# Front and attention stages written out, and the query and key pieces split by ScalarE and VectorE instead of GpSimd

### What is the reference?

```python
h = einsum('bhid,oi,od->bho', x, weighted_sum, weight)   # 16 x 512 x 256
h = concatenate([h, txt], axis=1)                        # 16 x 640 x 256
xn = layernorm(h)
Q, K, V = xn @ Wq.T + bq, xn @ Wk.T + bk, xn @ Wv.T + bv # 16 heads of 16
scores = Q @ K.T / 4                                     # causal, softmax
h = h + (softmax(scores) @ V) @ Wo.T + bo
h = h + ffn(layernorm(h))                                # 16 experts, gated
```

### Which lines change?

Each projected group of 320 columns is now split as it stands in its bank. ScalarE writes the first piece from the bank with the bias added, VectorE writes the remainder from the same bank (bias added, piece subtracted), ScalarE rounds the second piece, VectorE subtracts to the third. The bank is released by the remainder. The factor 0.25 of the queries goes into their weights. ScalarE copies the values out, VectorE no longer does. VectorE normalizes the next sequence after the pieces of this one, and splits the last quarter of the next input between them. GpSimd keeps the power alone. The loops of the front stage and of the attention stage are replaced by all sequences written out.

```diff
@@ front, ScalarE
-                act.wait_ge(part3, 4 * b)
...
+                for n in range(QK):
+                    act.wait_ge(ring_qk, QK * b + n + 1)
+                    nc.scalar.activation(piece(s, n, 0), ring_ps[:, n % 3, 0:HALF], ACT.Identity,
+                                         bias=bias_of(n)).then_inc(qk_high, 1)
+                    if n:
+                        middle(b, s, n - 1)
+                middle(b, s, QK - 1)
+                for t in range(NT):
+                    act.wait_ge(ring_v, NT * b + t + 1)
+                    nc.scalar.copy(v_out[:, s, t], ring_ps[:, (QK + t) % 3, 0:C]).then_inc(v_copied, 1)
+
+            def middle(b, s, n):
+                act.wait_ge(qk_rest, QK * b + n + 1)
+                nc.scalar.copy(piece(s, n, 1), rest[:, n % 4]).then_inc(qk_mid, 1)
@@ front, VectorE
+            def remainder(b, s, n):
+                dve.wait_ge(qk_high, QK * b + n + 1)
+                if QK * b + n >= 4:
+                    dve.wait_ge(qk_low, QK * b + n - 3)
+                nc.vector.scalar_tensor_tensor(out=rest[:, n % 4], in0=ring_ps[:, n % 3, 0:HALF], scalar=bias_of(n),
+                                               in1=piece(s, n, 0), op0=ALU.add, op1=ALU.subtract).then_inc(qk_rest, 1)
+            def low(b, s, n):
+                dve.wait_ge(qk_mid, QK * b + n + 1)
+                nc.vector.tensor_tensor(piece(s, n, 2), rest[:, n % 4], piece(s, n, 1), ALU.subtract).then_inc(qk_low, 1)
...
             def step(b, s, ahead):
                 transposed(b)
                 if ahead >= 1:
-                    norm(b + 1, 1 - s, ahead >= 2)
-                values(b, s)
+                    stats_of(b + 1, 1 - s, NT - 1)
+                    for t in range(NT - 2):
+                        stats_of(b + 1, 1 - s, t)
+                        if ahead >= 2:
+                            split_high(b + 2, s, t)
+                            split_low(b + 2, s, t)
+                    stats_of(b + 1, 1 - s, NT - 2)
+                    variance(b + 1)
+                for n in range(QK):
+                    remainder(b, s, n)
+                    if n == 0 and ahead >= 2:
+                        split_high(b + 2, s, NT - 2)
+                    if n == 1 and ahead >= 2:
+                        split_low(b + 2, s, NT - 2)
+                    if n:
+                        low(b, s, n - 1)
+                low(b, s, QK - 1)
+                if ahead >= 1:
+                    normalize(b + 1, 1 - s)
@@ front, GpSimd
-                for u in range(4):
-                    pool.wait_ge(part1, 4 * b + u + 1)
-                    nc.gpsimd.tensor_tensor(rest[:, u], qk[:, u], pieces[:, s, u, 0], ALU.subtract).then_inc(rest1, 1)
-                for u in range(4):
-                    pool.wait_ge(part2, 4 * b + u + 1)
-                    nc.gpsimd.tensor_tensor(pieces[:, s, u, 2], rest[:, u], pieces[:, s, u, 1], ALU.subtract).then_inc(part3, 1)
@@ front, TensorE
                     if n >= 3:
-                            pe.wait_ge(qk_out, 8 * b + n - 2)
+                        pe.wait_ge(qk_rest, QK * b + n - 2)
@@ front, every engine (here TensorE)
-            for s in range(2):
-                step(s, s, True)
-            with pe.Fori(1, B // 2 - 1) as i:
-                for s in range(2):
-                    step(2 * i + s, s, True)
-            step(B - 2, 0, True)
-            step(B - 1, 1, False)
+            for b in range(B):
+                step(b, b % 2, b + 1 < B)
@@ attention, every engine
-            step(1, 1, True, True, True)
-            with eng.Fori(1, B // 2 - 1) as i:
-                step(2 * i, 0, True, True, True)
-                step(2 * i + 1, 1, True, True, True)
-            step(B - 2, 0, True, True, True)
+            for b in range(1, B - 1):
+                step(b, b % 2, True, True, True)
```

More of the change, by code:

```diff
@@ L73, in front_phase @@
         xt_lo = sb("a_xt_lo", [P, NC, T], F32R)
-        qk = sb("a_qk", [P, 4, T])
-        rest = sb("a_rest", [P, 4, T])
+        rest = sb("a_rest", [P, 4, HALF])
         pieces = sb("a_pieces", [P, 2, 4, PARTS, T], BF16)
@@ L101, in front_phase @@
         ring_qk = sem("a_ring_qk")
-        qk_out = sem("a_qk_out")
+        qk_high = sem("a_qk_high")
+        qk_rest = sem("a_qk_rest")
+        qk_mid = sem("a_qk_mid")
+        qk_low = sem("a_qk_low")
         ring_v = sem("a_ring_v")
         v_copied = sem("a_v_copied")
[L105 to L108, removed]
         h_stored = sem("a_h_stored")
@@ L113, in front_phase @@
         STORES = 2
+        QK = 8
         tok_src = a["x_t"].rearrange("b (k p) t -> b p k t", p=P)
@@ L122, in load_x, with piece, bias_of @@
             sp.dma_start(x_in[:, s], tok_src[b]).then_inc(x_loaded[s], 16)
+        def piece(s, n, k):
+            return pieces[:, s, n // 2, k, n % 2 * HALF:(n % 2 + 1) * HALF]
+        def bias_of(n):
+            return bias_qk[:, n // 4, n // 2 % 2:n // 2 % 2 + 1]
         @block.sync
@@ L149, in step @@
                 sp.dma_start(scratch["h"][b], h[:, s]).then_inc(h_stored, 16)
-                sp.wait_ge(v_copied, NT * (b + 1))
-                sp.dma_start(scratch["v"][b], v_out[:, s]).then_inc(stored, 16)
                 if more:
@@ L156, in step @@
                     sp.dma_start(h[:, s, NT - 1, :], a["txt"][b + 2]).then_inc(txt_loaded[s], 16)
-                sp.wait_ge(part1, 4 * (b + 1))
-                sp.wait_ge(part2, 4 * (b + 1))
-                sp.wait_ge(part3, 4 * (b + 1))
+                sp.wait_ge(qk_high, QK * (b + 1))
+                sp.wait_ge(qk_mid, QK * (b + 1))
+                sp.wait_ge(qk_low, QK * (b + 1))
                 sp.dma_start(scratch["pieces"][b].rearrange("u c p t -> p (u c) t"),
                              pieces[:, s].rearrange("p u c t -> p (u c) t")).then_inc(stored, 16)
-            for s in range(2):
-                step(s, s, True, True)
-            with sp.Fori(1, B // 2 - 2) as i:
-                for s in range(2):
-                    step(2 * i + s, s, True, True)
-            for b in range(B - 4, B):
+                sp.wait_ge(v_copied, NT * (b + 1))
+                sp.dma_start(scratch["v"][b], v_out[:, s]).then_inc(stored, 16)
+            for b in range(B):
                 step(b, b % 2, b + 2 < B, b + 3 < B)
@@ L185, in project @@
             def project(b, s):
-                act.wait_ge(part3, 4 * b)
                 act.wait_ge(out_free, b)
-                for u in range(4):
[L189 to L196, removed]
-                for u in range(4):
-                    act.wait_ge(rest1, 4 * b + u + 1)
-                    nc.scalar.copy(pieces[:, s, u, 1], rest[:, u]).then_inc(part2, 1)
+                for n in range(QK):
[11 more added lines that the diff above has]
+                nc.scalar.copy(piece(s, n, 1), rest[:, n % 4]).then_inc(qk_mid, 1)
             h_out(0, 0)
-            act.wait_ge(w_made, 6)
+            act.wait_ge(w_made, 7)
             def step(b, s, more):
@@ L208, in step @@
                 project(b, s)
-            for s in range(2):
-                step(s, s, True)
-            with act.Fori(1, B // 2 - 1) as i:
-                for s in range(2):
-                    step(2 * i + s, s, True)
-            step(B - 2, 0, True)
-            step(B - 1, 1, False)
+            for b in range(B):
+                step(b, b % 2, b + 1 < B)
         @block.vector
@@ L229, in other_weights, with split_high @@
                 dve.wait_ge(loaded, 16 * 3)
-                nc.vector.tensor_copy(qkv_hi[:], stage_qkv[:]).then_inc(w_made, 1)
+                nc.vector.tensor_scalar(qkv_hi[:, 0], stage_qkv[:, 0], 0.25, None, ALU.mult).then_inc(w_made, 1)
+                nc.vector.tensor_copy(qkv_hi[:, 1:3], stage_qkv[:, 1:3]).then_inc(w_made, 1)
                 nc.vector.tensor_copy(bias_qk[:, 1], bias_in[:, 1]).then_inc(w_made, 1)
                 nc.vector.tensor_scalar(bias_qk[:, 0], bias_in[:, 0], 0.25, None, ALU.mult).then_inc(w_made, 1)
-                dve.wait_ge(w_made, 6)
-                nc.vector.tensor_tensor(qkv_lo[:], stage_qkv[:], qkv_hi[:].bitcast(F32), ALU.subtract).then_inc(w_made, 1)
-            def split(b, s, t):
+                dve.wait_ge(w_made, 7)
+                nc.vector.scalar_tensor_tensor(out=qkv_lo[:, 0], in0=stage_qkv[:, 0], scalar=0.25,
+                                               in1=qkv_hi[:, 0].bitcast(F32), op0=ALU.mult, op1=ALU.subtract).then_inc(w_made, 1)
+                nc.vector.tensor_tensor(qkv_lo[:, 1:3], stage_qkv[:, 1:3], qkv_hi[:, 1:3].bitcast(F32), ALU.subtract)\
+                  .then_inc(w_made, 1)
+            def split_high(b, s, t):
                 rows = slice(t * P, (t + 1) * P)
@@ L241, in split, with split_low @@
                 nc.vector.tensor_copy(x_hi[:, :, rows], x_in[:, s, :, rows]).then_inc(x_high, 1)
+            def split_low(b, s, t):
+                rows = slice(t * P, (t + 1) * P)
                 dve.wait_ge(x_high, 4 * b + t + 1)
```

(49 more changed lines are left out.)

### What does the profiler show before the change?

The page is one execution under the profiler, slowest core; times in us unless marked ns, Lnnn a source line. Parts: engine busy times, 40 slices in busy tenths (PEclk is TensorE's granted clock), DMA queues, the critical chain, the costliest instruction groups (busy, mean ns, idle before and its releaser), DMA issues.

```text
span 3736.2 us, 66193 instructions
## 1 busy us (share of the span) xinstructions
PE 3508.5 (94%) x24532; PEld 2936.9 (79%) x24532; DVE 2865.9 (77%) x6381; ACT 984.1 (26%) x1462; POOL 734.8 (20%) x923
## 2 busy tenths in 40 slices
PE   6888858999999999779999999999999999999998
PEld 6888824555555555479999999999999999999996
DVE  7777667888888888377877887787788778778866
ACT  2444415555555555421001101100110110011011
POOL 2434442323232323220000000000000000000002
PEclk9999958999999999889999999999999999999999
DMA  5555453343433443030000000000000000000000
GB/s 191 187 198 197 144 157 81 93 106 91 101 92 97 95 102 74 30 114 7 22 8 15 22 14 16 15 22 8 15 22 8 22 15 22 8 15 22 1 15 22
DMA packets 99511, 232.02 MB, mean 62 GB/s; under 512 B 13392, under 2 KB 53968, under 8 KB 99216
## 3 DMA queue, kind: packets, MB, share of 16 engines
q1 hardware_dynamic: 99216, 228.00, 20.8%
HBM read 153.59 MB, written 74.38 MB: 61 GB/s over the span
## 4 chain that ended last, share of the span: by engine, by line
PE 53%; DVE 3%; issue 1%; ACT 0%; POOL 0%; DMA 0%; POOLq 0%; DVEq 0%
PE c_q_ps L1531 12%; PE c_q_ps L1533 11%; PE c_q_ps L1532 11%; PE c_y_ps L1589 4%; PE c_y_ps L1590 3%; PE c_y_ps L1591 3%; PE c_y_ps L1566 2%; PE c_y_ps L1561 1%; DVE c_h_res L1505 1%; PE c_x_ps L1551 1%; PE c_x_ps L1552 1%; PE c_x_ps L1553 1%; PE c_x_ps L1611 1%; PE c_x_ps L1610 1%; PE c_x_ps L1600 1%
## 5 line engine op out<-in xcount | busy, mean ns | idle before, releaser
L1531 PE MATMUL c_q_ps<-c_p_hi,c_xt_hi 128*128 128x384 f32 x2560 | 888.1, 347 | 8.4 <-DVE c_qkv_odd L1352 3.8
L1533 PE MATMUL c_q_ps<-c_p_hi,c_xt_lo 128*128 128x384 f32 x2560 | 869.0, 339 | 0.0
L1532 PE MATMUL c_q_ps<-c_p_lo,c_xt_hi 128*128 128x384 f32 x2560 | 866.0, 338 | 0.0
L713 DVE TENSOR_REDUCE b_neg_max<-b_mx_ps 128x1 f32<-128x512 f32 (+3 forms) x1536 | 685.4, 484 | 118.9 <-PE b_mx_ps L814 82.5
L680 ACT ACTIVATE b_ex<-b_st_ps 128x1024 f32<-128x1024 f32 (+1 forms) x512 | 496.8, 971 | 456.7 <-PE b_st_ps L834 446.1
L1531 PEld LDWEIGHTS c_q_ps<-c_p_hi,c_xt_hi 128*128 128x128 f32 x2560 | 485.0, 189 | 43.6 <-issue 10.6
L811 PE MATMUL b_mx_ps<-b_ks,b_qs 96*128 96x512 bf16 (+3 forms) x1536 | 428.3, 317 | 89.2 <-DVE b_consts_bf L706 29.8
L1532 PEld LDWEIGHTS c_q_ps<-c_p_lo,c_xt_hi 128*128 128x128 f32 x2560 | 485.3, 190 | 25.2
L1533 PEld LDWEIGHTS c_q_ps<-c_p_hi,c_xt_lo 128*128 128x128 f32 x2560 | 484.7, 189 | 0.0
L1352 DVE SCALAR_TENSOR_TENSOR c_qkv<-c_q_ps,c_w,c_qkv 128x384 f32<-128x384 f32 x600 | 368.6, 616 | 103.6 <-PE c_q_ps L1533 99.9
L1352 DVE SCALAR_TENSOR_TENSOR c_qkv_odd<-c_q_ps,c_w,c_qkv_odd 128x384 f32<-128x384 f32 x525 | 323.6, 616 | 92.3 <-PE c_q_ps L1533 78.3
(11 more groups left out here) (212 smaller groups left out, 5630.3 us busy)
## 6 DMA issues: line engine op xcount, KB each, us to landing
a_x_in<-x_t SPq DMA_DIRECT2D x16, 2048.0 KB, 9.7
s_pieces<-a_pieces SPq DMA_DIRECT2D x16, 1920.0 KB, 7.5
b_qs<-s_pieces SPq DMA_DIRECT2D x64, 240.0 KB
b_ks<-s_pieces SPq DMA_DIRECT2D x64, 240.0 KB
s_h<-a_h SPq DMA_DIRECT2D x16, 640.0 KB, 10.6
s_v<-a_v_out SPq DMA_DIRECT2D x16, 640.0 KB, 3.4
b_qs<-s_pieces SPq DMA_DIRECT2D x64, 160.0 KB
b_ks<-s_pieces SPq DMA_DIRECT2D x64, 160.0 KB
```

What stands on the lines that cost most here:

```text
L713: last = nc.vector.tensor_reduce(neg_max[:, g % 2, j, to:to + 1], mx_bank[:, unit % 2, col:col + k1 - k0], AX.X, ALU.max, negate=True)
L1531: nc.tensor.matmul(dst, xt_hi[:, s, c, rows], p_hi[:, c, e], start=(c == 0), stop=False)
L1532: nc.tensor.matmul(dst, xt_hi[:, s, c, rows], p_lo[:, c, e], start=False, stop=False)
L1533: last = nc.tensor.matmul(dst, xt_lo[:, s, c, rows], p_hi[:, c, e], start=False, stop=(c == NC - 1))
```

### What were the times without the change?

| what | before |
|---|---|
| median of 3 runs | 3735.42 us (3734.12 to 3737.72) |
| profiled execution, its own time | 3737.91 us |
| span of that execution | 3736.2 us |
| TensorE busy | 3508.5 us, 94% |
| VectorE busy | 2865.9 us, 77% |
| ScalarE busy | 984.1 us, 26% |
| GpSimd busy | 734.8 us, 20% |
| TensorE, 88 to 440 us (front) | 304.0 of 352 us busy, granted clock 0.92 |
| TensorE, 560 to 1540 us (attention) | 930.2 of 980 us busy, granted clock 0.97 |

### What did the forecast say?

The order of work on VectorE was taken to set the front stage's pace. Some 22 us over fifteen sequences, about 5 at the stage's end and 26 from the attention loop made 53: 3735 becomes 3682 us, range 3655 to 3708.

### Did it help?

Change in run time: -2.3%.

The changed kernel takes 3651.1 us (median of 4 runs, 3646.07 to 3653.8), against 3736.22 for the kernel before (4 runs): a ratio of 0.9772, 95% interval 0.976 to 0.9784, about 85 us less. The profiled execution spans 3652.1 us.

The account below looks back on a forecast made before the run.

Parts of the forecast that it names:

- Attention: Attention loop: five returns, each costing 5.2 us by matmuls missing from a 60 us window; written out, 26 us go.
- The end of the front stage: End of front stage: last pieces leave about 5 us after the last value copy; without GpSimd's tail about 5 us saved.
- The single sequence: Front stage, VectorE's chain of 28.2 us per sequence: ends 1 to 2 us shorter, some 22 us over fifteen.
- the hand-offs: Front stage: hand-offs between ScalarE and VectorE cost about 1 us per sequence.
- what follows xn: Front stage: five value copies at 0.42 us, about 2 us per sequence, move from VectorE to ScalarE.
- The xn passes: Front stage, VectorE: five passes at 0.4 us instead of 7.14 us together give back about 5 us per sequence.
- The wait of 1.28 us for GpSimd's power ahead of xn: Front stage: the root's round trip of about 1.3 us no longer sits on the path.
- The sixteen new passes: Front stage, VectorE: sixteen new passes of 320 columns at an estimated 0.45 us each, 7.2 us per sequence.
- The fourth split: Front stage, VectorE: the fourth split now fills a wait; no size of its own given.
- The way to slower: Front stage: each group's four passes run serially, 2 us not 1; sequence grows 6 us, kernel near 3790; slower's chance 0.03.

### Why was the prediction right in kind and short in size?

The forecast was 3682 us, 53 less, in a range from 3655 to 3708; measured were 3651, 85 less and 4 below the range.

**The main cause.** Of the 84 us between the two profiled spans 57 are the front stage's and 28 the attention stage's (the experts stage took 1.8 more). The 57 come from taking the subtractions off GpSimd (55 of them with both loops put back). While GpSimd subtracted, VectorE's normalizing passes (xn) took 1.49 us each instead of 0.40, TensorE stood 3.7 us per sequence behind them, and then ran at a lowered clock. In the sequence of the page before, the five xn passes ran from 172.48 to 179.54 us, and GpSimd beside them:

```profile
172.41 5.66 POOL L316 TENSOR_TENSOR a_rest<-a_qk,a_pieces 128x640 f32<-128x640 f32 x4
178.03 5.58 POOL L319 TENSOR_TENSOR a_pieces<-a_rest,a_pieces 128x640 bf16<-128x640 f32 x4
```

In the kernel before, with GpSimd's passes cut to one column (most of its work left out) and nothing else moved, the time fell from 3742.6 to 3654.2 us, the normalizing passes to 0.407 us, and the granted clock of the stage rose from 0.92 to 1.00. In the changed kernel, with six GpSimd subtractions that nothing reads laid over those passes, they went back to 7.08 us for five and the kernel to 3784.6 us. The rest of the gain is the attention loop: written out alone it took the kernel from 3734.0 to 3706.1 us.

**Attention, right.** I forecast 26 us from five returns of 5.2 us each. The stage lost 28.5 us, and the loop written out alone 28. I had counted the matmuls that were missing from a window, so the sum held more than the wait: behind one of the five waits of TensorE, 4.23 us up to 816.18, it ran at a granted clock of 0.53 until 821.5 us. The Trainium skill says in "Runtime: NRT & Kernel Launch", section "Instruction fetch mechanics", that a taken branch to code outside the two pages held makes the engine fetch before it can go on. The trace fits that for attention, where five waits of 22.4 us in all, in which TensorE waited for no other engine, vanish with the loop; that they are fetches, no run shows. It does not show such a cost in the front stage, whose loop written out alone made a ratio of 1.0005 (0.9995 to 1.0015).

**The end of the front stage, right.** I forecast 5 us for GpSimd's last subtractions, which stood behind the last value copy. From the last xt_lo (VectorE's pass that splits the transposed input, one per sequence) to attention's first load it was 26.05 us before (467.46 to 493.51) and 20.04 after (416.12 to 436.16), 6.0 less.

**The single sequence, the step that failed.** I added up VectorE's chain of one sequence, passes given away against passes taken on, and ended "1 to 2 us shorter per sequence, some 22 us over fifteen". From the first xt_lo to the last the fifteen gaps shrank from 424.66 to 373.48 us, 51 less, 3.4 each: of the 32 us by which the whole forecast fell short, 29 are in this step. Two of its terms were mis-sized by about 1 us per sequence each, the hand-offs and what follows xn, and the sum did not give the result that I wrote. Cut at the same rows, the sequence that I had read and one after compare so:

| stretch of one sequence | before, us | after, us | difference |
|---|---|---|---|
| xt_lo to the fourth token statistic | 10.45 | 10.45 | 0 |
| on to xn before, to the first remainder after | 4.87 | 1.31 | -3.56 |
| remainders, low passes and the fourth split | none | 8.84 | +8.84 |
| the five xn passes | 7.06 | 1.70 | -5.36 |
| end of xn to the next xt_lo | 5.82 | 2.67 | -3.15 |
| sum | 28.20 | 24.97 | -3.23 |

- The xn passes were priced at 5 us less and gave 5.4. The wait of 1.28 us for GpSimd's power ahead of xn went, as priced.
- The sixteen new passes were priced at 7.2 us and the hand-offs between ScalarE and VectorE at 1 us, 8.2 together. Without the 1.73 us of the fourth split, the stretch takes 7.1 us for both: eight pairs 0.86 us apart make 6.9, and the hand-offs cost next to nothing, as VectorE runs the later pairs with no idle time between them.
- The fourth split was to fill a wait. It still takes 1.73 us of VectorE's chain, 1.85 before.
- What follows xn was priced at 2 us, the five value copies. It gave 3.15, and it was not the copies: 0.47 us went by until the first one freed a bank, and after its 3.69 us wait TensorE ran the last two value groups in 2.73 us (180.01 to 182.74), with a granted clock of 0.64 in the 4 us from 180. After the change the same twelve matmuls took about 1.5 us at a clock of 1.00, and beside xn instead of behind it. I named that wait in the prediction and never priced what stands behind it, nor what the clock does there. Two rows of TensorE's timeline before, then the window (length; PE, PEld, DVE, ACT, POOL busy; clock, DMA, GB/s):

```profile
180.01 0.58 PE L383 MATMUL a_ring_ps<-a_qkv_hi,a_xt_hi 128*128 128x256 f32 x1 [3.69 <-DVE a_v_out L284]
180.61 0.41 PE L385 MATMUL a_ring_ps<-a_qkv_hi,a_xt_lo 128*128 128x256 f32 x1
```

```profile
180.00:184.00 4.00, 3.99 (x23) 3.99 (x24) 1.47 (x4) 0.00 (x0) 3.61 (x3) 0.64 0.00 0
```

- I read one sequence of 28.2 us. The thirteen gaps from 71.60 to 444.43 us have a mean of 28.68, with single ones from 27.8 to 29.2; the same stretch after has 24.90 (68.85 to 392.61 over 13). The difference is 3.78 us, of which TensorE's waits make 2.6 (3.69 less 1.05); the rest, 1.1, is about what its lowered clock cost in the twelve matmuls above (2.73 less 1.5).
- My own terms, as listed (5, 2 and 1.3 us less, 7.2 and 1 more), add up to 0.1 us less; the "1 to 2" stood on an overlap that I did not price.

**The way to slower** was that each group's four passes would run one after another, 2 us a group. They overlapped: 0.86 us a group on VectorE.

**What the new split costs.** With GpSimd's work cut to one column in the kernel before, so that VectorE is spared the new passes too, a sequence took 22.7 us on average and TensorE was busy for 306.5 of 312 us; the changed kernel takes 24.9. GpSimd's passes cost the front stage 87 us (493.5 against 406.9); moving them to VectorE and ScalarE brings 57 of these, and the other 29 are, by difference, the price of doing the work there.

**Left open.** With the loops put back the front stage of the changed kernel lasted 438.29 us, 2.1 more than the 436.16 without them. Why the front loop's returns cost so little where those of attention cost over 5 us each was not tried.

### What carries over to other kernels?

Before pricing a VectorE pass, look at its shortest and its median duration: a factor of three at one shape is a sign that another engine's work lies over it; here it was, and moving that work away paid for doing it elsewhere. When TensorE is the one that waits, price the wait and the slower matmuls behind it: here 3.7 us of waiting cost about 1.2 more in lowered clock. Take the mean of all repeats from the trace, not one of them.

### What did the runs show of the hardware?

- Under GpSimd's subtractions VectorE's xn pass (one tile in SBUF beside two columns of scalars) goes from 0.40 to 1.48 us, its low pass (two tiles in SBUF) from 0.48 to 1.23; its remainder, with one of two tiles in a bank, stays at 0.54. Over xn GpSimd's passes took 1.44 us each (8.62/6), and xn passes went by at about one per GpSimd pass (7.08/5 = 1.42). The Trainium skill, "SBUF — State Buffer", section "Who interferes with whom", says that the two engines share a pair of ports, that copies, casts and passes with scalars can enter two-port modes and then contend for it, the first to issue holding it for a whole instruction, that a VectorE pass with two inputs in SBUF contends with a GpSimd pass that reads SBUF, and that a pass with at most one input in SBUF outside those modes does not contend. The durations of all three passes fit that; which mode xn ran in, no row shows.
- After waits of 3.7 and 6.8 us TensorE went on at the lower of its two levels: granted clock 0.50, 1.2 of 2.4 GHz, from 180 to 182 us in the kernel before and from 207 to 212.7 with GpSimd busy over xn (matmuls of 256 columns at 0.41 us against 0.28).
- Written out, a loop with five returns saved 28 us in the attention stage and nothing measurable (ratio 1.0005) in the front stage of the same kernel.
